# Graph attention and graph convolution: the softmax's exponential in two halves, one per PSUM bank

## What was changed

exp_b issues two activations of 500 columns instead of one of 1000, each after the exponent matmul of its own bank. TensorE counts one up for each exponent matmul, ScalarE one for each half, and the scores of a bank wait for the half that reads that bank. All other waits on these two counters are doubled to match.

```diff
-                if place < 2:
-                    pe.wait_ge(exp_done, upto_b(b, k, UNITS, u + 1))
-                elif place == 2:
+                if place == 2:
                     pe.wait_ge(max_done, upto(b, NC, UNITS, 1))
-                else:
-                    pe.wait_ge(exp_done, upto_b(b, k, UNITS, u))
                 for a in range(2):
                     h = 2 * pair + a
+                    if place < 2:
+                        pe.wait_ge(exp_done, upto_b(b, k, 2 * UNITS, 2 * u + 1 + a))
+                    elif place > 2:
+                        pe.wait_ge(exp_done, upto_b(b, k, 2 * UNITS, 2 * u - 1 + a))
                     last = mm(bank_b(k, u)[0:P, a, 0:C], FO[0:KS, h, P * i:P * i + P], FS[:, slot(k, 3), h, :],
                               start=True, stop=True)
...
                 for a in range(2):
                     h = 2 * pair + a
-                    last = mm(bank_b(k, u)[0:P, a, 0:C], FO[0:KX, h, P * i:P * i + P], FQ[:, slot(k, 2), h, :],
-                              start=False, stop=True, skip_group_check=True)
-                last.then_inc(sx_full, 1)
+                    mm(bank_b(k, u)[0:P, a, 0:C], FO[0:KX, h, P * i:P * i + P], FQ[:, slot(k, 2), h, :],
+                       start=False, stop=True, skip_group_check=True).then_inc(sx_full, 1)
...
-                pe.wait_ge(exp_done, upto_b(b, k, UNITS, 2 * i + 4))
+                pe.wait_ge(exp_done, upto_b(b, k, 2 * UNITS, 4 * i + 8))
...
             def exp_b(b, k, u):
-                act.wait_ge(sx_full, upto(b, k, UNITS, u + 1))
-                if u >= 4 or not (isinstance(k, int) and k == 0):
+                if u >= 4 or k >= 1:
                     act.wait_ge(pv_done, upto(b, k, T, u // 2 - 1))
-                nc.scalar.activation(banks(E[0:P, u % 4, :]), bank_b(k, u)[0:P, :, 0:C], ACT.Exp, scale=0.2
-                                     ).then_inc(exp_done, 1)
+                for a in range(2):
+                    act.wait_ge(sx_full, upto(b, k, 2 * UNITS, 2 * u + a + 1))
+                    nc.scalar.activation(E[0:P, u % 4, C * a:C * a + C], bank_b(k, u)[0:P, a, 0:C], ACT.Exp, scale=0.2
+                                         ).then_inc(exp_done, 1)
```

More of the change, by code:

```diff
@@ L399, in _ @@
                 load_rows(b, b, NC - 1)
-                sp.wait_ge(sx_full, (b + 1) * (NC * UNITS))
+                sp.wait_ge(sx_full, (b + 1) * (NC * UNITS * 2))
                 apart(sp)
@@ L680, in _ @@
             dve.sem_inc(y_out, 16)
-            dve.sem_inc(exp_done, 2)
+            dve.sem_inc(exp_done, 4)
             dve.sem_inc(m16_ready, 2)
@@ L1096, in quarter @@
                 if k >= 2:
-                    pool.wait_ge(sx_full, upto(b, back(k, 1), UNITS, 0))
+                    pool.wait_ge(sx_full, upto(b, back(k, 1), 2 * UNITS, 0))
                 apart(pool)
```

## The computation

```python
scores = jnp.einsum('hbnd,hbdm->hbnm', f_self, f_other)
masked = a_h * scores
masked = jnp.where(masked >= 0, masked, 0.2 * masked)
masked = masked / jnp.sqrt(jnp.float32(ATT))
masked = masked + jnp.where(a_h == 0, jnp.float32(-1000000000.0), jnp.float32(0.0))
attn = jax.nn.softmax(masked, axis=-1)
attn = attn * jnp.where(a_h == 0, jnp.float32(0.0), jnp.float32(1.0))
node_features = jnp.einsum('bhnm,bhmo->bhno', attn, feats)
```

## Where the time went without the edit

| what | value |
|---|---|
| time, median of 3 runs (lowest to highest) | 7182.49 us (7179.69 to 7187.9) |
| the profiled execution: its time | 7177.85 us |
| its span in the profile | 7175.8 us |
| TensorE matmuls busy | 6538.0 us, 91% |
| VectorE busy | 5922.1 us, 83% |
| ScalarE busy | 3176.1 us, 44% |
| GpSimd busy | 1201.2 us, 17% |

### Profiler output for the unedited kernel

The page is one execution under the profiler, slowest core; times in us unless marked ns, Lnnn a source line. Parts: engine busy times, 40 slices in busy tenths (PEclk is TensorE's granted clock), DMA queues, the critical chain, the costliest instruction groups (busy, mean ns, idle before and its releaser), DMA issues.

```text
span 7175.8 us, 102028 instructions
## 1 busy us (share of the span) xinstructions
PE 6538.0 (91%) x40566; PEld 2930.4 (41%) x40566; DVE 5922.1 (83%) x8885; ACT 3176.1 (44%) x3538; POOL 1201.2 (17%) x823
## 2 busy tenths in 40 slices
PE   6999999999999999999999999999999999999989
PEld 3333443334433344333443334433344333443334
DVE  6999569994799947999489994899948999389981
ACT  2555325553255533555235552355523555145550
POOL 1221022210222102221022210222102221022200
PEclk8999999999999999999999999999999999999999
DMA  3111121111211122110211102111021110211100
GB/s 92 55 59 46 25 73 55 60 43 34 70 58 59 35 45 64 56 62 29 53 60 56 60 29 55 60 57 59 25 61 55 61 62 18 64 61 58 61 12 5
DMA packets 196181, 368.57 MB, mean 51 GB/s; under 512 B 83771, under 2 KB 120635, under 8 KB 195707
## 3 DMA queue, kind: packets, MB, share of 16 engines
q1 hardware_dynamic: 195706, 362.05, 16.7%
HBM read 337.43 MB, written 24.58 MB: 50 GB/s over the span
## 4 chain that ended last, share of the span: by engine, by line
PE 60%; DVE 25%; ACT 11%; issue 2%; DMA 1%; SPq 0%; POOL 0%; DVEq 0%; ACTq 0%; POOLq 0%
PE pB L645 16%; PE pB L502 11%; DVE pA L703 11%; PE pO L527 11%; ACT E L988 11%; DVE pB L730 10%; PE pB L515 8%; PE pA L459 6%; PE pB L459 1%; PE pB L649 1%; PE pO L563 1%; PE misc L477 1%; PE misc L437 1%; DMA A<-in_adj 1%; DVE cm L703 1%
## 5 line engine op out<-in xcount | busy, mean ns | idle before, releaser
L988 ACT ACTIVATE E<-pB 125x1000 f32<-125x1000 f32 x2168 | 2170.0, 1004 | 2192.6 <-PE pB L515 2192.4
L730 DVE SCALAR_TENSOR_TENSOR pB<-pB,MT 125x1000 f32<-125x1000 f32 x2168 | 2645.2, 1220 | 127.0 <-PE pB L502 123.0
L703 DVE CUSTOM_DVE_ANT_0 pA<-pA,M 125x1000 f32<-125x1000 f32 x2088 | 2501.0, 1198 | 284.8 <-PE pA L459 234.6
L502 PE MATMUL pB<-FS,FO 96*125 96x500 bf16 x4336 | 1386.8, 402 | 375.2 <-ACT E L988 373.2
L459 PE MATMUL pA<-FO,FS 96*125 96x500 bf16 x4176 | 1313.5, 396 | 107.7 <-DVE cm L703 73.9
L1112 POOL TENSOR_SCALAR M<-A 125x1000 bf16<-125x1000 f32 x576 | 591.2, 1026 | 4449.4 <-DVE cm L703 2149.3
L515 PE MATMUL pB<-FQ,FO 98*125 98x500 bf16 x4336 | 1292.0, 379 | 0.5 <-DVE pB L730 0.2
L645 PE MATMUL pB<-AT,MT 125*64 125x500 fp8e4 x10368 | 1186.2, 377 | 37.7 <-DVE MT L878 37.6
L527 PE MATMUL pO<-E,VA 125*17 125x500 f32 x9216 | 1193.3, 590 | 4.8 <-ACT E L988 4.8
L502 PEld LDWEIGHTS pB<-FS,FO 96*125 96x125 bf16 x4336 | 432.0, 136 | 1434.2 <-ACT E L988 1373.9
L976 ACT COPY MT<-misc 125x1000 bf16<-125x1000 bf16 x576 | 574.1, 997 | 521.6 <-PE misc L477 521.3
(11 more groups left out here) (90 smaller groups left out, 2520.5 us busy)
## 6 DMA issues: line engine op xcount, KB each, us to landing
A<-in_adj SPq DMA_DIRECT2D x576, 488.3 KB
scratch<-E SPq DMA_DIRECT2D x48, 375.0 KB, 2.7
FO<-scratch SPq DMA_DIRECT2D x48, 375.0 KB, 12.1
FS<-scratch SPq DMA_DIRECT2D x288, 62.5 KB, 4.2
E<-in_x SPq DMA_DIRECT2D x48, 125.0 KB
X<-in_x SPq DMA_DIRECT2D x16, 375.0 KB
out<-H SPq DMA_DIRECT2D x8, 750.0 KB
MT<-in_L_gnn_Ws SPq DMA_DIRECT2D x6, 16.0 KB
```

The source lines that it names most:

```text
L502: last = mm(bank_b(k, u)[0:P, a, 0:C], FO[0:KS, h, P * i:P * i + P], FS[:, slot(k, 3), h, :], start=True, stop=True)
L703: v.tensor_tensor_reduce(pu, pu, banks(M16[:, p % 3, :]), 1.0, NEG, ALU.add, ALU.max, cm[:, p // NJ % 2, h, p % NJ:p % NJ + 1]).then_inc(m ...
L730: v.scalar_tensor_tensor(out=pu, in0=pu, scalar=0.0, op0=ALU.max, in1=MT[:, slot(k, 2), i, :].unsqueeze(1).broadcast_to([P, 2, C]), op1=AL ...
L988: nc.scalar.activation(banks(E[0:P, u % 4, :]), bank_b(k, u)[0:P, :, 0:C], ACT.Exp, scale=0.2).then_inc(exp_done, 1)
```

## A guess before measuring

Inside chunks VectorE was taken to set the pace, nearly tied with the chain of scores, ReLU, exponent and exponential. Savings of 60 and 46 us, summed as 105 and trimmed a little, gave 7,100 us (7,040 to 7,185, 8 times in 10).

## On the chip

New time over old: 0.9903, so faster.

| what | before | after |
|---|---|---|
| time, median of 4 runs each (lowest to highest) | 7184.24 us (7179.69 to 7187.9) | 7113.66 us (7111.87 to 7118.78) |
| ratio after to before, 95% interval | | 0.9903, 0.9886 to 0.992 |
| the profiled execution: its time, its span | 7177.85, 7175.8 us | 7118.78, 7116.7 us |
| TensorE, ScalarE busy | 6538.0, 3176.1 us | 6632.3, 3309.5 us |

The kernel is 0.97% faster, 70.6 us by the medians and 59.1 us between the two profiled executions. In the listings the lines after the removed one move up by one: the ReLU is L729, the maximum L702, the value matmuls L526.

The account below looks back on a forecast made before the run.

Parts of the forecast that it names:

- 60 us where both passes run (inside chunks): Inside chunks: 960 pairs of steps, two thirds free of VectorE's shift and finishing work, were to give some 60 us.
- 46 us in the closing stretch: Closing stretch, without a maximum: TensorE's 0.24 us wait behind the exponential was to vanish in 192 pairs, 46 us.
- the 23 us that the prediction took off its sum of 105: Whole kernel: a little taken off the 105 us, since the ties may pass to the other chain sooner.
- the ReLU can start about 0.1 us sooner: Inside chunks: of about 0.3 us off the exponential's chain per pair, VectorE lets through about 0.1 us before limiting.
- The feared cost: Second score matmul loses its overlapped weight load, 0.1 us in 2,304 pairs, half on the path: 7,300 us; slower: 0.12.
- the 1.15 of the estimate: ScalarE: both exponential halves were estimated at 1.15 us instead of 1.00, the extra 0.15 us off the path.

## Review

### Why the sum was right and its larger term wrong

The prediction gave 7100 us (7040 to 7185) from 7182; measured were 7113.66 us. The direction, the size and the range held. Of its two terms, 60 us where both passes run (inside chunks) and 46 us in the closing stretch, the end of a graph's attention where pass B runs alone, the larger one is wrong. That the total came near is partly luck: the missing 60 us were partly made up by the 23 us that the prediction took off its sum of 105, by a closing stretch that gave 59 instead of 46 us, and by a few microseconds of clock that it did not have.

**The main cause is the closing stretch.** There TensorE stood 0.24 us in every pair of units behind a whole exponential of 1.00 us. With halves its scores start 0.43 instead of 0.83 us after the exponent matmuls ahead of them, and the pair of scores, now drawn out by the wait for the second half, delays the values by 0.11 us more than before: about 0.30 us for a pair, 3.26 to 2.96 us. The stretch fell from 75.1 to 69.3 us for a graph and the steps leading into it from 109.2 to 107.6 us (in the graphs where the clock did not fall): 7.4 us in each of 8 graphs, 59 us. The mechanism was that of the prediction, and its term of 46 us was too small, because it counted only the visible idle time of 0.24 us: 0.30 us in its 192 pairs are 58 us. With halves in this stretch alone it took 554.1 us summed over the graphs, against 555.0 with the whole change and 601.2 before, and the steps leading into it 108.6 us. The two traces differ by 59.1 us and the medians by 70.6; where the other 11 us lie was not traced, but a second trace of the kernel before, of 7192.64 us, had 10 us more in its last chunks alone.

**The step that failed: "the ReLU can start about 0.1 us sooner" inside chunks, 60 us.** It measured zero. One step holds one unit of either pass, and in steps without the mask's turns or VectorE's finishing work the ReLUs start 2.40 and 2.23 us apart by turns, before and after. The middle chunks, those with both passes and no stage change, took 2724.4 us before and 2728.8 after; with the halves inside chunks alone they took 2730.8. What the prediction read was right in its parts: the ReLU of one step did start just as its scores ended, and TensorE did wait 0.67 us for the exponential. But these are two different steps of a pair. Where the ReLU waits, TensorE's scores come behind the value matmuls, these behind the scores for the maximum, and these behind the end of the previous maximum; no exponential stands in that circle. Where TensorE waits for the exponential, its scores are in time anyhow. The freed time became a wait for the maximum: TensorE's idle time before the scores for the maximum grew from 5.0 to 22.8 us in 400 us. That this circle holds the step was shown by cutting the value matmuls to half their columns, 1.03 to 0.62 us: the longer step fell from 2.40 to 2.26 us and a pair by 0.11 us. So the 0.1 us that VectorE had left was there, as predicted; the exponential was not what held it.

**What the prediction did not have: the clock.** TensorE's granted clock falls to 0.50, 1.2 GHz, for some microseconds at changes of stage. Some of these falls stand in every graph of every trace; two come only in some. In two traces of the kernel before, the clock fell at the beginning of the closing stretch in 2 and 5 of 8 graphs, at 1.6 to 4.1 us each, and a second time at the start of chunk 1 in 1 and 0 of 7; with the whole change, and with the halves inside chunks alone, in none. In the first trace the falls ahead of the closing stretch come to 6.6 us of the 65.3 us that this part gave. So halves inside chunks went with fewer falls, though they shorten no step.

With halves in the closing stretch alone the kernel took 7170.81 us (ratio 0.997 to the kernel before beside it), its clock falling a second time in chunk 1 in 6 of 7 graphs and ahead of the closing stretch in 5 of 8; halves in the first 16 units of a graph as well removed all of the former and none of the latter (7143.77 us, ratio 0.993). These two are not pure parts of the change: their whole exponentials start 0.08 us later than before, and TensorE is less busy in them inside chunks (179.3 and 179.6 of the 200 us from 2200 to 2400 us) than before (182.7) and than with the whole change (186.3) or with halves inside chunks alone (187.4).

Halves as such do not keep the clock up: with halves everywhere and the value matmuls moved ahead of the scores for the maximum (174.9 us) it fell a second time in chunk 1 in 6 of 7 graphs, but never ahead of the closing stretch; with the values cut to half their columns (175.6 us) it was 0 of 7 and 4 of 8. That the kernels with the busiest TensorE showed neither fall is all that these runs show; why the clock fell in some graphs and not in others of one execution, and at which of the two places, stays open. The Trainium skill, "TensorE: Matmul & The Clock Gate", section "A second HAM failure mode: psum-queue depth-cycling", tells of a kernel whose short idle gaps between groups of matmuls let the clock go up and down. These traces agree only in part: from 2200 to 2400 us TensorE idled 2.1 us before the scores of pass B with the whole change, 15.2 before it and 18.3 with halves in the closing stretch alone, in the order of their falls, but 0.9 us in the kernel with half the columns, which had falls too.

**The feared cost** was a score matmul that loses its early weight load to a wait of its own, 7300 us. A second wait by itself cost nothing: where both halves were done, the pair of score matmuls took 0.64 us with its two weight loads together, as before. Where the second half was still running, the pair is drawn out to 0.73 us in the closing stretch, its second weight load waiting 0.34 us for ScalarE, and what follows starts 0.11 us later, less than the 0.40 us gained ahead of it. Two halves took 1.07 us back to back, not the 1.15 of the estimate.

### What to carry to other kernels

A wait on one engine and a late start on another belong to one chain only if they lie in the same turn of the loop: follow the circle through both turns of an alternating loop before adding their gains. Splitting a producer by PSUM bank pays where the consumer's wait for it ends last, here 0.30 us a pair where nothing else ran and nothing where another circle held the step. Before crediting a change with steps, look at the granted clock at every change of stage; some microseconds at half clock, in some graphs only, made up a good part of the differences between the kernels here: with halves in the closing stretch alone the stage from the convolutions to the start of chunk 1 took 2540.0 us against 2507.0 with the whole change.

### What the runs showed of the hardware

An exponential of 500 columns out of PSUM takes 588 ns in the mean, one of 1000 took 1004 ns; two halves back to back take 1.07 us, against 1.00 us, so halving costs ScalarE 0.07 us a unit. The Trainium skill, "VectorE: DVE Perf Modes", section "The TRN2 errata — SBUF-src ops pay a fixed extra latency per instruction", gives 172 cycles plus one per element at 1.2 GHz for ScalarE out of PSUM, estimated 560 and 977 ns; the trace is 3 to 5% above.

Four heads' value matmuls, each with 17 output partitions at its own 32, took 1.03 us and those of two heads 1.02 us: they run side by side, and only their columns count (0.62 us for 250). The Trainium skill, "TensorE: Matmul & The Clock Gate", section "Part 3: Packing small matmuls — row/col tiling", says that outputs at partitions 32j land in separate column groups that work at once; the trace agrees.
